# Two layers of attention on one core: one of four key tiles of the probabilities turned in blocks on VectorE and placed by DMA

## The chip, the cores and the metric

The kernel runs on one core of a Trainium2 chip. The metric is the device time of one execution in microseconds; the lower, the better. TensorE (PE) multiplies and transposes, VectorE (DVE), ScalarE (ACT) and GpSimd (POOL) work element by element, and the queue of SyncE (SP) issues nearly all DMA transfers.

## The reference, cut to what matters

Two transformer layers work on x of shape 4 x 512 x 128 (4 batches, 512 tokens, width 128), all in float32. Each layer has self-attention with 16 heads of width 64, cross-attention to 32 context tokens, and a feed-forward part, each behind a normalisation that is modulated by a condition. The first layer rotates queries and keys (rotary embedding). The part that the change touches is self-attention:

```python
sim = jnp.einsum('bhnd,bhmd->bhnm', q, k) * DH ** (-0.5)
a = jax.nn.softmax(sim, axis=-1)
o = jnp.einsum('bhnm,bhmd->bhnd', a, v)
```

## The kernel before

A unit is one batch in one layer; there are eight (`UNITS`), four of the first layer and then four of the second. In a unit the 16 heads are taken two by two, which makes 64 pairs `g` in all. For a pair, TensorE makes queries and keys (lines 862 to 864, each product in three matmuls of high and low parts), then for each of four tiles of 128 queries the scores of both heads against 512 keys (`score_rows`, line 983). VectorE takes the row maxima (line 1472) and ScalarE the exponentials with their sums (line 1225). The probabilities now lie with queries on the partitions; the product with the values needs keys there. So TensorE turns them: for each of four key tiles and two heads one group `t` of four 128x128 transposes (`turn_probs`, line 994) into one of three PSUM buffers (`pj_bank`), from where ScalarE copies each group to `probsT` (`tc`, line 1235). TensorE then multiplies by the values, four key tiles times two heads (`weigh`, line 1017), and VectorE multiplies by the reciprocals of the sums (`divide`, line 1490). The reciprocals are turned on TensorE (line 1002), copied by ScalarE to `r_row`, stored to device memory by SP (`rc`, line 718) and spread from there over the partitions (`rd`, line 726).

What else is done for a unit runs between its pairs: normalisations (root chains of small VectorE instructions, lines 67 to 84), values, the output projection (line 1031), cross-attention (its 32-wide blocks are transposed on VectorE, lines 1497 and 1516), and the feed-forward part.

Each engine works through its instructions in order. The order is written out by tables (`PAIR_TIMES`, `UNIT_TIMES`, `ONCE_TIMES`): every step has a time relative to its pair or unit, all steps are sorted by it, and every engine, and SP's queue, takes its own steps in that order. The times are only keys for sorting. Semaphores hold a step until what it needs is done.

In steady state of the second layer TensorE's order in a period is: keys and queries of the pair after next, scores of query tiles 2 and 3, the product with the values of the pair before, four groups of transposes, scores 0 and 1 of the next pair, the reciprocals, four groups of transposes, and then steps of the unit.

## Time and profile before

| what | value |
|---|---|
| median of 3 runs | 1169.11 us (1167.88 to 1169.44) |
| the profiled execution | 1169.53 us |
| its span, first to last instruction | 1167.7 us |
| TensorE, VectorE, ScalarE, GpSimd busy | 94%, 68%, 72%, 37% |
| mean granted clock of TensorE | 0.978 |

Busy times are sums over the profiled execution. The ends of matmuls are modelled, since they are pipelined: the step from one start to the next tells what a matmul costs.

### The profile page before, as it was taken

To read this page: it belongs to the slowest core of one execution; us is meant where nothing else is said; L and a number is where in the kernel's file an instruction comes from. 1 tells how busy PE (TensorE), PEld (TensorE's weight loads), DVE (VectorE), ACT (ScalarE), POOL (GpSimd) and SP (SyncE) were. 2 spreads that over 40 slices of the span, in tenths; PEclk is the share of its full clock that TensorE was granted. 3 is DMA by queue.
4 is the path that set the end of the run, shared out by engine and by line. 5 is a ranking of instruction groups with operands and counts; after the bars stand their busy time and mean duration, and the time that the engine had idled before them with its cause. 6 is when DMAs were issued, how large, how long until landed. Compare 5 with 4: busy or idle time off the path is not lost.

```text
span 1167.7 us, 20030 instructions
## 1 busy us (share of the span) xinstructions
PE 1097.2 (94%) x6910; PEld 743.2 (64%) x6910; DVE 792.4 (68%) x1625; ACT 837.8 (72%) x1951; POOL 428.1 (37%) x352
## 2 busy tenths in 40 slices
PE   3999999999999999999999989999999999999965
PEld 2667666666756667556665656766666676667454
DVE  7665748887588866889567774686748764685354
ACT  2888767778677786688866788688768778688601
POOL 1755347975389644996007200030002100030021
PEclk8999999999999999999999999999999999999977
DMA  7012320000000000011110117000100000000000
GB/s 199 28 60 92 101 73 28 27 21 19 20 19 20 28 19 19 10 28 37 44 39 29 31 43 100 20 28 19 28 20 28 20 20 22 17 19 19 28 1 9
DMA packets 48579, 41.82 MB, mean 36 GB/s; under 512 B 21216, under 2 KB 34400, under 8 KB 48480
## 3 DMA queue, kind: packets, MB, share of 16 engines
q1 hardware_dynamic: 47760, 39.24, 12.2%
q10 hardware_dynamic: 720, 1.31, 0.3%
q8 instruction: 56, 0.92, 0.3%
q14 instruction: 43, 0.35, 0.1%
HBM read 33.98 MB, written 6.55 MB: 35 GB/s over the span
## 4 chain that ended last, share of the span: by engine, by line
PE 75%; POOL 8%; DVE 8%; ACT 6%; issue 3%; DMA 0%; DVEq 0%; ACTq 0%; POOLq 0%
PE o_bank L1017 17%; PE pj_bank L994 16%; PE s_pair L983 15%; PE pj_bank L862 5%; PE pj_bank L1031 4%; PE pj_bank L864 4%; PE pj_bank L863 4%; POOL rot_b L795 3%; ACT arena L1225 3%; PE pj_bank L1065 3%; PE pj_bank L1081 2%; POOL cqT L797 2%; DVE rot_b L1449 1%; ACT arena L1235 1%; PE pj_bank L939 1%
## 5 line engine op out<-in xcount | busy, mean ns | idle before, releaser
L1472 DVE TENSOR_REDUCE negmax<-s_pair 128x2 f32<-128x1024 f32 x256 | 302.3, 1214 | 132.7 <-PE s_pair L983 132.2
L1225 ACT ACTIVATE arena<-s_pair,negmax 128x512 f32<-128x512 f32 x512 | 349.3, 704 | 48.4 <-DVE negmax L1472 47.7
L1235 ACT COPY arena<-pj_bank 128x512 f32<-128x512 f32 x512 | 266.5, 599 | 68.5 <-PE pj_bank L994 68.1
L994 PEld LDWEIGHTS pj_bank<-ident,arena 128*128 128x128 f32 x2048 | 223.8, 140 | 56.4 <-ACT arena L1225 42.0
L994 PE MATMUL pj_bank<-ident,arena 128*128 128x128 f32 x2048 | 256.2, 276 | 1.2 <-ACT arena L1225 0.4
L1017 PE MATMUL o_bank<-arena,v_sb 128*64 128x512 f32 x1024 | 235.2, 601 | 0.0
L795 POOL TENSOR_TENSOR rot_b<-rot_b,rope_cs 128x512 f32<-128x512 f32 x95 | 123.8, 1303 | 135.8 <-DVE rot_b L1449 135.4
L819 POOL TENSOR_TENSOR c_probs<-c_probs,c_negmax 128x512 f32<-128x512 f32 x32 | 34.1, 1066 | 368.0 <-DVE c_negmax L1501 368.0
L1017 PEld LDWEIGHTS o_bank<-arena,v_sb 128*64 128x64 f32 x1024 | 68.1, 137 | 133.7 <-issue 132.2
L983 PE MATMUL s_pair<-k_hi,q_hi 64*128 64x512 f32 x512 | 118.6, 452 | 12.1 <-DVE k_lo L1460 6.2
L1225 ACT ACTIVATION_READ_ACCUMULATOR arena<-s_pair,negmax 128x1 f32 x512 | 112.5, 220 | 0.0
L983 PE MATMUL s_pair<-k_lo,q_hi 64*128 64x512 f32 x512 | 103.9, 393 | 0.0
L983 PE MATMUL s_pair<-k_hi,q_lo 64*128 64x512 f32 x512 | 103.7, 393 | 0.0
L983 PEld LDWEIGHTS s_pair<-k_hi,q_hi 64*128 64x128 f32 x512 | 49.6, 185 | 55.7 <-ACT arena L1225 21.8
L797 POOL TENSOR_TENSOR rot_a<-rot_a,rot_b 128x512 f32<-128x512 f32 x63 | 81.1, 1287 | 4.9
L786 POOL TENSOR_TENSOR x_new<-x_new,bias_rows 128x512 f32<-128x512 f32 x16 | 20.5, 1282 | 158.4 <-DVE h_f L1415 158.4
L1449 DVE STREAM_SHUFFLE rot_b<-pj_bank 128x512 f32<-128x512 f32 x96 | 70.7, 737 | 0.0
L1490 DVE TENSOR_TENSOR oT<-o_bank,r_sb 128x512 f32<-128x512 f32 x64 | 43.3, 677 | 28.8 <-PE o_bank L1017 27.4
L1448 DVE TENSOR_TENSOR rot_a<-pj_bank,rope_cs 128x512 f32<-128x512 f32 x64 | 43.9, 687 | 22.9 <-PE pj_bank L864 21.1
L1199 ACT COPY v_sb<-pj_bank 128x512 f32<-128x512 f32 x64 | 38.6, 612 | 26.6 <-PE pj_bank L864 25.7
L983 PEld LDWEIGHTS s_pair<-k_lo,q_hi 64*128 64x128 f32 x512 | 50.0, 186 | 11.0
L983 PEld LDWEIGHTS s_pair<-k_hi,q_lo 64*128 64x128 f32 x512 | 50.2, 187 | 4.3
(176 smaller groups left out, 1676.5 us busy)
## 6 DMA issues: line engine op xcount, KB each, us to landing
r_sb<-r_s SPq DMA_DIRECT2D x128, 128.0 KB, 2.9
stage<-w SPq DMA_DIRECT2D x11, 256.0 KB, 3.0
vw_s<-x_new SPq DMA_DIRECT2D x8, 256.0 KB, 2.4
vw<-vw_s SPq DMA_DIRECT2D x32, 64.0 KB, 2.3
arena<-w ACTq DMA_DIRECT2D x5, 256.0 KB, 4.9
x_sb<-x SPq DMA_DIRECT2D x4, 256.0 KB, 3.2
cqT<-w SPq DMA_DIRECT2D x2, 512.0 KB, 9.9
wo<-w SPq DMA_DIRECT2D x2, 512.0 KB, 9.1
```

Of the source, the lines that this page charges most:

```text
L795: pool.tensor_tensor(swapped, swapped, rope_cs[:, 1, :], ALU.mult).then_inc(S["sin_mul"], 1)
L797: pool.tensor_tensor(out, out, swapped, ALU.add).then_inc(S["rope_add"], 1)
L862: pe.matmul(out, a_hi, b_hi, start=True, stop=False)
L863: pe.matmul(out, a_lo, b_hi, start=False, stop=False)
L864: return pe.matmul(out, a_hi, b_lo, start=False, stop=True)
L983: ins = pe.matmul(out[:, head, :], q[half(head), c, ts], k[half(head), c, :], start=(n == 0), stop=(n == 2))
L994: ins = pe.transpose(pj("t", g, i)[:, t * P:(t + 1) * P], probs[:, g % 2, t, head, kt * P:(kt + 1) * P], ident[:, :])
L1017: ins = pe.matmul(o_bank[half(head), :], v_sb[:, kt, h * DH:(h + 1) * DH], probsT[:, kt, head, :], start=(kt == 0), stop=(kt == KT - 1))
L1225: act.activation(probs[:, g % 2, t, head, :], scores("sm", g, t)[:, head, :], ACT.Exp, bias=negmax[:, g % 2, t, head:head + 1], accum_out= ...
L1235: act.copy(probsT[:, i // 2, i % 2, :], pj("t", g, i)).then_inc(S["pt_made"], 1)
L1449: dve.stream_shuffle(b2, bank_, SWAP).then_inc(S["rope_mul"], 1)
L1472: dve.tensor_reduce(negmax[:, g % 2, t, :], scores("sm", g, t)[:, :, :], AX_X, ALU.max, negate=True).then_inc(S["max_made"], 1)
```

## The change

Of the eight groups of transposes of a pair, the two of the last key tile (`KT - 1`) are taken from TensorE, and their two copies from ScalarE. In their place VectorE transposes this key tile in blocks of 32x32, in four instructions of 128x256 for a pair (`turn_blocks`: two query tiles and one head each). That leaves every block turned but on the wrong partitions. SP stores the result of each head to device memory in four transfers of 32 partitions (`spill_turned`), which put the blocks in place, and loads it back as the last tile of `probsT` in one transfer of 128 partitions (`load_turned`). The tokens of `probsT` are then in another order (32-blocks first), so ScalarE's remaining copies write in this order and the division reads in it. The product with the values waits for each head by itself, and for the last key tile for the load.

The probabilities of query tiles 0 and 1 keep two buffers (`probs_a`), those of tiles 2 and 3 have one (`probs_b`); `turned_b` has two. The tables of times are replaced throughout. In the second layer TensorE now does the scores 0 and 1 of the next pair right behind the product with the values, and then six groups of transposes in a row; in the first layer it does four groups, the queries of the pair after next, two groups, and then those scores. On VectorE the block transposes stand behind the row maxima of tiles 2 and 3 (and the lower halves of keys and queries in the second layer), ahead of the row maxima of the next pair. On SP the order in a period is: stores of head 0 (`bs`), stores of head 1, load of head 0 (`bl`), store of the reciprocals, load of head 1, spreading of the reciprocals. The normalisation of the context (`ctxn`) moves ahead of the first row maxima.

```diff
 PAIR_TIMES = {
     True: {
...
-        "t": (3.467, 3.668, 4.162, 4.825, 6.499, 6.5, 6.77, 7.35),
-        "tc": (3.599, 3.675, 3.792, 3.89, 4.844, 5.201, 5.473, 5.508),
...
+        "t": (1.796, 2.235, 2.281, 3.875, 4.72, 4.99),
+        "tc": (2.726, 2.963, 3.016, 3.501, 3.689, 4.988),
...
+        "b": (2.446, 3.519, 4.854, 7.942),
+        "bs": (1.317, 1.906),
+        "bl": (3.94, 7.887),
     },
     False: {
...
+        "sm": (-15.462, 0.282),
...
+        "t": (2.255, 2.717, 2.814, 3.96, 4.33, 4.736),
...
+        "b": (0.762, 2.265, 3.03, 5.022),
+        "bs": (-0.039, 2.862),
+        "bl": (4.484, 8.963),
...
-    ("ctxn",): (-3.647,),
+    ("ctxn",): (-16.295,),
...
-        arena = sb("arena", [P, 6 * QT, N])
-        probs = arena[:, 0:4 * QT, :].rearrange("p (s t h) n -> p s t h n", s=2, h=2)
-        probsT = arena[:, 4 * QT:6 * QT, :].rearrange("p (s h) n -> p s h n", h=2)
+        probs_a = sb("probs_a", [P, 2, QT // 2, 2, N])
+        probs_b = sb("probs_b", [P, QT // 2, 2, N])
+        probsT = sb("probsT", [P, KT, 2, N])
+        turned_b = sb("turned_b", [P, 2, 2, N])
...
+            def spill_turned(g, head):
+
+                sp.wait_ge(S["b_made"], at("b_made", "b", g, 2 + head))
+                if g >= 2:
+                    sp.wait_ge(b_in[head], 16 * (g - 1))
+                keys = turned_s[g % 2, head].rearrange("(c k) (b n) -> b k c n", k=BLK, n=P)
+                for b in range(QT):
+                    sp.dma_start(keys[b], turned_b[b * BLK:(b + 1) * BLK, g % 2, head, :].rearrange("k (c n) -> k c n", n=P)
+                                 ).then_inc(b_spilled[head], 16)
+
+            def load_turned(g, head):
+
+                sp.wait_ge(b_spilled[head], 16 * QT * (g + 1))
+                if g:
+                    sp.wait_ge(S["av_done"], at("av_done", "av", g - 1, KT - 1))
+                sp.dma_start(probsT[:, KT - 1, head, :], turned_s[g % 2, head]).then_inc(b_in[head], 16)
...
-                pe.wait_ge(S["pt_made"], at("pt_made", "tc", g, 2 * kt + 1))
                 for head in range(2):
+                    if kt < KT - 1:
+                        pe.wait_ge(S["pt_made"], at("pt_made", "tc", g, 2 * kt + head))
+                    else:
+                        pe.wait_ge(b_in[head], 16 * (g + 1))
...
-                if i == 0 and g >= 2:
-
-                    act.wait_ge(S["pj_full"], at("pj_full", "t", g - 2, 2 * KT - 1))
+                old = g - 2 if t < QT // 2 else g - 1
+                if old >= 0 and t in (0, QT // 2):
+
+                    act.wait_ge(S["pj_full"], at("pj_full", "t", old, 2 * (KT - 1 - 1) + head))
+                    act.wait_ge(S["b_made"], at("b_made", "b", old, t // (QT // 2) * 2 + head))
+                if g >= 2 and i == 0:
                     act.wait_ge(S["recip_made"], at("recip_made", "recip", g - 2))
...
-                act.copy(probsT[:, i // 2, i % 2, :], pj("t", g, i)).then_inc(S["pt_made"], 1)
+                act.copy(by_block(probsT[:, i // 2, i % 2, :]), pj("t", g, i).rearrange("p (t b n) -> p t b n", t=QT, n=BLK)
+                         ).then_inc(S["pt_made"], 1)
...
+            def turn_blocks(g, i):
+
+                tiles, head = i // 2, i % 2
+                dve.wait_ge(S["exp_made"], at("exp_made", "exp", g, 2 * (2 * tiles + 1) + head))
+                if g >= 2:
+                    dve.wait_ge(b_spilled[head], 16 * QT * (g - 1))
...
+                rows = probs_b[:, :, head, :] if tiles else probs_a[:, g % 2, :, head, :]
+                cs = slice(tiles * 2 * BLK, (tiles + 1) * 2 * BLK)
+                out = turned_b[:, g % 2, head, :].rearrange("p (c n) -> p c n", n=P)[:, :, cs]
+                dve.transpose(out.rearrange("p c (t n) -> p t c n", n=BLK),
+                              rows[:, :, (KT - 1) * P:].rearrange("p t (c n) -> p t c n", n=BLK)
+                              ).then_inc(S["b_made"], 1)
```

## Rows read from the trace of the kernel before

**Rows 1.** The page, busy us (share of the span) and instructions of each engine.

```profile
PE 1097.2 (94%) x6910; PEld 743.2 (64%) x6910; DVE 792.4 (68%) x1625; ACT 837.8 (72%) x1951; POOL 428.1 (37%) x352
```

**Rows 2.** Windows: us, busy us of each engine, granted clock, DMA share, GB/s.

```profile
100.00:600.00 500.00, 485.11 (x3089) 325.15 (x3086) 364.42 (x760) 371.95 (x865) 300.05 (x240) 0.99 0.11 33
600.00:1100.00 500.00, 490.08 (x3133) 329.47 (x3133) 331.18 (x643) 388.84 (x915) 69.03 (x60) 1.00 0.12 29
```

**Rows 3.** The page, the chain that ended last, by engine and by line.

```profile
PE 75%; POOL 8%; DVE 8%; ACT 6%; issue 3%; DMA 0%; DVEq 0%; ACTq 0%; POOLq 0%
PE o_bank L1017 17%; PE pj_bank L994 16%; PE s_pair L983 15%; PE pj_bank L862 5%; PE pj_bank L1031 4%; PE pj_bank L864 4%; PE pj_bank L863 4%; POOL rot_b L795 3%; ACT arena L1225 3%; PE pj_bank L1065 3%; PE pj_bank L1081 2%; POOL cqT L797 2%; DVE rot_b L1449 1%; ACT arena L1235 1%; PE pj_bank L939 1%
```

**Rows 4.** The chain in order of time: start, us, engine and line.

```profile
901.76 3.59 PE o_bank L1017 x16
905.35 1.92 PE pj_bank L994 x16
...
909.06 1.77 PE pj_bank L994 x16
...
914.80 0.23 PE pj_bank L863
```

**Rows 5.** Groups by line: count, busy us, mean ns, idle before, releaser.

```profile
L1235 ACT COPY arena<-pj_bank 128x512 f32<-128x512 f32 x512 | 266.5, 599 | 68.5 <-PE pj_bank L994 68.1
L994 PE MATMUL pj_bank<-ident,arena 128*128 128x128 f32 x2048 | 256.2, 276 | 1.2 <-ACT arena L1225 0.4 <-DVE rot_b L1449 0.3 <-DVE c_probs L1376 0.3
```

**Rows 6.** Groups by line, shapes kept apart.

```profile
L1516 DVE STREAM_TRANSPOSE c_probsT<-c_probs 128x512 f32<-128x512 f32 x16 | 11.0, 690 | 0.8 <-POOL c_probs L825 0.8
L1548 DVE TENSOR_TENSOR x_new<-pj_bank,x_new 128x512 f32<-128x512 f32 x16 | 11.0, 687 | 17.1 <-PE pj_bank L1065 11.8 <-PE pj_bank L1081 5.3
...
L1253 ACT COPY k_diag<-kc 64x256 f32<-64x256 f32 x8 | 3.3, 408 | 0.1
...
L1545 DVE TENSOR_TENSOR x_new<-s_pair,x_res 128x128 f32<-128x128 f32 x4 | 1.2, 292 | 6.6 <-PE s_pair L1031 6.6
```

**Rows 7.** Waits of VectorE from 100 to 600 us: total us, times, longest.

```profile
DVE negmax L1472 <- PE s_pair L983: 49.6, 27, 5.2
DVE x_new L1548 <- PE pj_bank L1031: 30.0, 4, 7.5
```

**Rows 8.** Waits of TensorE from 100 to 600 us.

```profile
PE pj_bank L862 <- DVE h_lo L1467: 6.1, 3, 2.0
```

**Rows 9.** TensorE in time: start, us, idle before and releaser.

```profile
406.32 0.51 PE L862 MATMUL pj_bank<-h_hi,f_hi 128*128 128x512 f32 x1 [2.02 <-DVE h_lo L1467]
```

**Rows 10.** Windows, the stretch behind that wait (PE, PEld, DVE, ACT, POOL, clock).

```profile
406.40:410.10 3.70, 3.70 (x9) 2.45 (x9) 2.25 (x11) 2.71 (x4) 3.54 (x4) 0.55 0.00 0
```

**Rows 11.** The lower halves by themselves: ns, shortest, median and longest.

```profile
L1467 DVE TENSOR_TENSOR h_lo<-h_f,h_hi x24: 674/692/1790, 13.4 to 1151.7; 128x512 fp32r<-128x512 f32 x24
```

**Rows 12.** The block transposes by themselves, the same columns.

```profile
L1516 DVE STREAM_TRANSPOSE c_probsT<-c_probs x16: 654/700/711, 218.8 to 1134.5; 128x512 f32<-128x512 f32 x16
```

**Rows 13.** The page, DMA issues: count, KB each, median us to landing.

```profile
stage<-w SPq DMA_DIRECT2D x11, 256.0 KB, 3.0
vw_s<-x_new SPq DMA_DIRECT2D x8, 256.0 KB, 2.4
vw<-vw_s SPq DMA_DIRECT2D x32, 64.0 KB, 2.3
```

**Rows 14.** Issues of one line on SP: ns that one occupies the queue.

```profile
L701 SPq DMA_DIRECT2D vw<-vw_s x32: 303/598/1333, 134.9 to 679.5; - x32
```

**Rows 15.** All engines in time: last exponential of a pair, product with the values.

```profile
905.09 0.21 ACT L1225 ACTIVATION_READ_ACCUMULATOR arena<-s_pair,negmax 128x1 f32 x1
...
917.49 3.65 PE L1017 MATMUL o_bank<-arena,v_sb 128*64 128x512 f32 x16
```

**Rows 16.** Waits of SP's queue over the span.

```profile
SPq L718 <- ACT r_row L1242: 698.0, 60, 20.0
```

**Rows 17.** TensorE in time at the start.

```profile
29.75 0.45 PE L884 MATMUL pj_bank<-ident,h_f 128*96 128x128 f32 x1 [3.56 <-DVE h_f L1367]
```

357 lines of the change are left out of this document (187 added, 170 removed).

## Prediction, made before the changed kernel had run

> **What bounds the kernel now.** I read the page's busy times first, then the same by stretch, then the chain that ended last, and then TensorE alone in time. TensorE is busy 94% of the span and no other engine is over 72% [rows 1]. By stretch it is idle 14.9 of 500 us while the first layer runs and 9.9 of 500 us in the second; VectorE is idle 136 and 169 us in the same stretches [rows 2]. The rest of its 70.5 us of idle time, 45.7, lies before 100 us and after 1100 us, where a single unit runs with little beside it. The chain that ended last runs through TensorE for 75% of its length, and the transposes of the probabilities (line 994) are 16% of it [rows 3]. In time, one pair of heads follows the next with no gap: 16 transposes take 1.92 us right behind the 16 products with the values (3.59 us), and the next 16 take 1.77 us right behind the small transpose of the reciprocals [rows 4]. The reader should see that these times are steps between starts; a single transpose is listed with 276 ns [rows 5] but the next one starts 0.11 us later. So a group that leaves TensorE's queue gives its 0.44 to 0.48 us back, provided that nothing else becomes late.
>
> **Transposes and copies removed.** Each of 64 pairs loses two of eight groups of four transposes on TensorE, and the two copies out of PSUM that followed them on ScalarE.
> - TensorE: 128 groups at 1.77/4 = 0.44 to 1.92/4 = 0.48 us make 56.6 to 61.4 us; I take 0.45, so -57.6 us. From below: a quarter of the 16% that line 994 has in the chain is 46.7 us [rows 3]. From above: a quarter of its 256.2 us of busy time is 64 us [rows 5].
> - ScalarE: 128 copies at 266.5/512 = 0.52 us [rows 5] are 67 us. ScalarE is not the bound (72%), so I count nothing.
> - The remaining copies write their 512 columns in pieces of 32. The nearest row is the ScalarE copy of 64x256 into pieces of 32, 408 ns against 599 for 512 columns [rows 6, 5]: (599 - 408)/256 = 0.75 ns a column, no sign of a price for pieces. The division now walks its three tiles in pieces as well; I take it as unchanged, 0 to 0.1 us for each of 64, on VectorE.
>
> **Block transposes added on VectorE.** Four instructions of 128x256 per pair, 256 in all. The trace has the same operation on 128x512 at 690 ns; an addition takes 687 ns for 512 columns and 292 for 128, so a column costs 1.03 ns and 256 columns should take 0.42 us [rows 6]. Bounds: half of 690, 0.35 us, if nothing is fixed, and 0.69 if the length does not matter: 90 to 177 us in all. I take 0.42 (shape and slope are both close), 108 us. 64 pairs over some 1070 us (the span less its start and its end) are 30 in each stretch of 500 us, and 30 x 4 x 0.42 = 50 us. Cover in the second layer: VectorE goes from 331 to 381 of about 473 us (81%) and keeps 92 us idle: nothing on the path. In the first layer it goes from 364 to 414 of about 473 us: 88%, idle 59 us where it was 136 [rows 2]. Its idle time there is mostly waits for scores and accumulators (49.6 and 30.0 us) [rows 7], so there is room, but a VectorE with half the slack is late more often. TensorE's waits for VectorE's lower halves in this stretch are 6.1 us in three waits [rows 8]. One that ends at 406.32 was 2.02 us long [rows 9], and behind it the granted clock was 0.55, about the lower of the two levels (1.2 of 2.4 GHz): nine matmuls took 3.70 us [rows 10] that at 0.23 each [rows 4] take 2.1. Such a wait costs 2.0 + 1.6 = 3.6 us. Two more of that kind are my price for the first layer: +7 us; ends 0 (slack enough) and +27 (the whole saving of 30 pairs at 0.9 us).
>
> A rule speaks here. In the traces an ordinary lower half on VectorE takes 692 ns in the median but 1790 at worst [rows 11], the transposes 711 at worst of 16 [rows 12]. The Trainium skill (SBUF — State Buffer, "SBUF: two separate sides") says that a VectorE instruction with two SBUF inputs, or in a two-port mode, and a GpSimd instruction exclude each other from one shared port pair for a whole instruction. By the rows the block transposes are not among those held up, and I count nothing. If they were, about half of the first layer's 128 (GpSimd is busy 60% there) would take 1.1 us longer, 70 us of VectorE, and the first layer would lose its whole saving; that is inside the first rival below.
>
> **The way through device memory.** Per pair SP issues eight stores of 64 KB (32 partitions, pieces of 512 bytes) and two loads of 256 KB beside three transfers of today. The nearest rows: the store of 256 KB lands in 2.4 us, the load of 64 KB in pieces of 512 bytes in 2.3, the load of 256 KB in 3.0 [rows 13]. One issue of the pieced load occupies SP 0.60 us in the median, 0.30 to 1.33 [rows 14]. So from the last block transpose of a head: four issues 2.4, landing 2.4, issue of the load about 0.5, landing 3.0, together 8.3 us; with issues of 0.30 it is 7.1 and with 1.33 it is 11.2. What it has: in the second layer the last exponential of a pair ends at 905.30, and the products that use this pair start at 917.49 [rows 15]; the fourth key tile's second head is the last eighth of them, 3.1 us later. That is 15.3 us, 14.4 when the period is shorter by 0.9. The block transposes of the second head stand on VectorE behind those of the first and two lower halves, up to 3 us. Slack 3 us or more: hidden, 0 us. SP is occupied about 10 x 0.55 + 1.4 = 7 of 15 us, so its queue holds. What stands behind a waiting instruction: the second store waits for the last block transpose, and behind it in SP's order stand the first load, the store of the reciprocals, the second load and the spreading of the reciprocals; the division waits for that last one, and TensorE's next products wait for the division, a period later. SP's long waits today are for the reciprocals, 698 us in 60 waits [rows 16], so it has had time. On VectorE the row maxima of the next pair stand behind the block transposes that wait for the last exponentials; in the new order these maxima are needed only after ScalarE's copies.
> At the very end nothing covers the way: the last pair's products would start about 4.5 us after its last exponential and reach the fourth tile after 7; the data come after 8.3 to 10: +1 us, ends 0 and +4.
>
> **The new order.** In the second layer TensorE now does the first scores of the next pair between the products and the transposes, and six groups in a row. That takes away the wait for the last exponential (the first 16 cost 1.92, not 1.77 us), 0.15 x 32 = 5 us, which the 0.45 above counts only in part; against it ScalarE's copies (0.52) are slower than TensorE's groups (0.44) with three buffers, some 0.2 us in six groups, 6 us. I set these against each other. At the start, the normalisation of the context moves ahead of the first row maxima on VectorE, whose chain step there is a wait for GpSimd and ScalarE; TensorE waited 3.56 us for it at 29.75 us [rows 17]. I take -2, ends -3.6 and 0. The second halves of the probabilities have one buffer instead of two: the exponentials wait for transposes that stand some 10 us ahead: 0.
>
> **Sum.** The profiled execution took 1169.5 us (span 1167.7 and 1.8 around it; 0.4 above the median of the runs). -57.6 + 7 + 1 - 2 = -51.6, so 1118 us. Its own range: 1102 (groups -64, first layer and end 0, start -3.6) to 1136 (groups -47, first layer +14).
>
> **Rivals.**
> - VectorE becomes the bound of the first layer. For it: 88% busy there, and the 59 us left contain waits that cannot all be moved. Against it: its largest waits are for TensorE, which come earlier with less work ahead. The first layer then stays as it is (its 30 x 0.9 = 27 us are lost where 7 are in the sum): 1138 us, and up to 1160 if a block transpose costs 0.69.
> - The data of the fourth key tile come late in every pair. Place: the wait of the seventh and eighth product, on the load. Price: whatever the way takes over 14.4 us less VectorE's delay, in each of 64 pairs. It decides from 51.6/64 = 0.8 us per pair. For it: SP's queue is in order and its loads stand behind waits of other heads; with issues at 1.33 us the way takes 11.2 and the slack is gone. Against it: the median issue, and 12 us of other products between. With 1.8 us late in each pair the sum is 1118 + 115, with 1 us 1118 + 64 = 1182 us: slower.
> - Nothing is gained, because TensorE is not really the bound: its busy time is modelled, and its weight loads are busy 64% [rows 1]. Against it: the unbroken sequence [rows 4]. Then the time stays at 1169. The Trainium skill (Perfetto Trace Analysis, "Identifying the Most-Contended Engine") says that matmul busy time is a poor measure of the room left and to use the busy share of weight loads; by that reading there is a third left, but it speaks of the distance to the peak, and here the queue itself is full.
> - More than the sum: the new order also closes waits of TensorE, whose 25 us of idle time between 100 and 1100 us could shrink by ten, and the first layer costs nothing: 1098 us.
>
> **How the numbers follow.** The likeliest case has 0.62, VectorE as the bound 0.15, late data 0.13, no gain 0.04, more gain 0.06. A measurement of this kernel can tell about 0.2% (2.3 us) from no change. Faster: 0.62 + 0.15 + 0.06 = 0.83; same 0.04; slower 0.13. The range takes in the likeliest case, the first rival to its upper end and part of the better case: 1100 to 1160 us, leaving out 0.13 + 0.04 and a little.
>
> **What would show it.** After the change the transposes on TensorE should number 1536 and be busy some 192 us; block transposes 256 at about 0.42 us; TensorE still 93% busy or more between 100 us and the last unit; VectorE near 88% in the first layer; stores and loads landing in 2.4 and 3.0 us, and no wait of TensorE for the load except at the end. It is wrong if TensorE's products wait for that load in many pairs, if block transposes take 0.6 us, or if TensorE's waits for VectorE in the first layer pass 20 us.

## The result: 20 us gained where 51 were forecast

The changed kernel takes 1149.19 us (median of 4 runs, 1149.01 to 1150.12) beside 1168.99 us of the kernel before on the same chip: 0.9834 of its time, 95% interval 0.9822 to 0.9846. The forecast was 1118 us. The direction was right; the gain is 19.8 us instead of 51.

The profile after, in the order in which the views were read before. The page's busy us, share of the span and instructions of each engine:

```profile
PE 1056.4 (92%) x6398; PEld 684.3 (60%) x6398; DVE 872.3 (76%) x1881; ACT 775.9 (68%) x1827; POOL 427.7 (37%) x352
```

The windows of the two layers (us, then busy us of TensorE, weight loads, VectorE, ScalarE and GpSimd, granted clock, DMA share, GB/s):

```profile
100.00:600.00 500.00, 469.51 (x2863) 298.90 (x2859) 405.65 (x872) 342.97 (x816) 297.67 (x238) 0.99 0.34 93
600.00:1100.00 500.00, 482.42 (x2965) 310.69 (x2965) 366.53 (x771) 360.91 (x849) 68.82 (x60) 0.99 0.37 94
```

Beside [rows 1]: TensorE lost 40.8 us of busy time, but the span only 19.4. Its idle time grew from 70.5 to 91.9 us, in the first stretch from 14.9 to 30.5 and in the second from 9.9 to 17.6 [rows 2]. The chain that ended last, by engine:

```profile
PE 61%; DVE 15%; POOL 12%; ACT 6%; issue 4%; DMA 1%; DVEq 0%; SPq 0%; ACTq 0%
```

TensorE had 75% of it [rows 3]; VectorE and GpSimd now have 27% between them. The mechanism itself does what was forecast. The groups of VectorE's block transposes, and from the page the products with values and the new transfers (count, KB each, us to landing):

```profile
L1552 DVE STREAM_TRANSPOSE turned_b<-probs_b 128x256 f32<-128x256 f32 x128 | 52.1, 417 | 10.3 <-ACT probs_b L1270 10.1 <-issue 0.2
L1552 DVE STREAM_TRANSPOSE turned_b<-probs_a 128x256 f32<-128x256 f32 x128 | 50.6, 421 | 0.1
```

```profile
L1060 PE MATMUL o_bank<-probsT,v_sb 128*64 128x512 f32 x1024 | 238.3, 605 | 0.2 <-DMA probsT<-turned_s 0.2
...
turned_s<-turned_b SPq DMA_DIRECT2D x512, 64.0 KB, 1.8
probsT<-turned_s SPq DMA_DIRECT2D x128, 256.0 KB, 2.7
```

A block transpose takes 0.42 us as forecast, the transfers land sooner than the nearest rows [rows 13], and TensorE's products waited for a load 0.2 us in the whole run. TensorE's waits for VectorE's lower halves fell from 6.1 us [rows 8] to 1.3 in the first layer, and all its waits for VectorE there from 12.0 to 8.6. But its largest wait between 100 and 600 us (total, times, longest) is now that of the scores for exponentials. Before:

```profile
PE s_pair L983 <- ACT arena L1225: 0.9, 3, 0.3
```

After:

```profile
PE s_pair L1023 <- ACT probs_a L1270: 17.6, 18, 2.8
...
PE pj_bank L902 <- DVE h_lo L1513: 1.3, 5, 0.4
```

A second measure is used below: the length of a unit, from the first product with values of its first pair to the same of the next unit, read from TensorE's records. Units 1 to 3 belong to the first layer (the steps of the unit before run between their pairs), 5 and 6 wholly to the second. The removed groups are 8 x 0.9 = 7.2 us of a unit. Each ratio is to the kernel before as it ran beside that kernel (medians 1167.89 to 1169.67 us).

| kernel | us, median | ratio to before (95%) | unit 1 | unit 5 |
|---|---|---|---|---|
| before | 1168.99 | | 140.6 | 129.4 |
| after | 1149.19 | 0.9834 (0.9822 to 0.9846) | 141.0 | 126.8 |
| removal alone, old order | 1126.71 | 0.9646 (0.9631 to 0.9660) | 138.0 | 121.7 |
| removal alone, new order | 1147.29 | 0.9826 (0.9809 to 0.9842) | 140.0 | 126.6 |
| mechanism, old order | 1195.12 | 1.0219 (1.0193 to 1.0245) | 142.2 | 130.1 |
| new order, no mechanism | 1236.23 | 1.0570 (1.0554 to 1.0585) | 152.1 | 136.8 |

So the first layer gained nothing in units 1 and 2 (140.6 to 141.0, 140.6 to 140.5) and 0.8 us in unit 3, and the second 2.6 us a unit. Unit 0, with no steps of a unit before it, gained 6.3 us (132.5 to 126.2). The runs of this table are told next.

### The profile page after: what moved, and what is told of

It is laid out like the page before. It is cut to its first block, busy times and chain, and to the rows that moved or that the text cites. A ratio compares the mean times of both kernels' runs of the same rounds, so it can differ in the third digit from the quotient of the medians.

```text
span 1148.3 us, 20404 instructions
## 1 busy us (share of the span) xinstructions
PE 1056.4 (92%) x6398; PEld 684.3 (60%) x6398; DVE 872.3 (76%) x1881; ACT 775.9 (68%) x1827; POOL 427.7 (37%) x352
## 4 chain that ended last, share of the span: by engine, by line
PE 61%; DVE 15%; POOL 12%; ACT 6%; issue 4%; DMA 1%; DVEq 0%; SPq 0%; ACTq 0%
PE o_bank L1060 14%; PE s_pair L1023 13%; PE pj_bank L1034 9%; PE pj_bank L902 5%; POOL rot_b L835 5%; PE pj_bank L1074 4%; PE pj_bank L903 4%; PE pj_bank L904 4%; DVE negmax L1518 4%; POOL cqT L837 3%; PE pj_bank L1108 3%; PE pj_bank L1124 3%; POOL rot_a L837 2%; ACT probs_a L1270 2%; ACT probsT L1280 2%
## 5 line engine op out<-in xcount | busy, mean ns | idle before, releaser
L1280 ACT COPY probsT<-pj_bank 128x512 f32<-128x512 f32 x384 | 202.6, 600 | 132.4 <-PE pj_bank L1034 132.0
L1060 PE MATMUL o_bank<-probsT,v_sb 128*64 128x512 f32 x1024 | 238.3, 605 | 0.2 <-DMA probsT<-turned_s 0.2
L1270 ACT ACTIVATE probs_b<-s_pair,negmax 128x512 f32<-128x512 f32 x256 | 172.9, 688 | 66.8 <-DVE negmax L1518 66.4
L1270 ACT ACTIVATE probs_a<-s_pair,negmax 128x512 f32<-128x512 f32 x256 | 174.2, 687 | 13.7 <-DVE negmax L1518 12.3
L1034 PE MATMUL pj_bank<-ident,probs_a 128*128 128x128 f32 x768 | 155.2, 284 | 4.6 <-DVE rot_b L1495 1.8
L1060 PEld LDWEIGHTS o_bank<-probsT,v_sb 128*64 128x64 f32 x1024 | 68.8, 138 | 137.2 <-issue 135.6
L1034 PE MATMUL pj_bank<-ident,probs_b 128*128 128x128 f32 x768 | 146.6, 273 | 0.0
L1034 PEld LDWEIGHTS pj_bank<-ident,probs_a 128*128 128x128 f32 x768 | 87.9, 140 | 59.2 <-ACT probs_b L1270 22.3
L1034 PEld LDWEIGHTS pj_bank<-ident,probs_b 128*128 128x128 f32 x768 | 95.9, 141 | 0.0
L837 POOL TENSOR_TENSOR rot_a<-rot_a,rot_b 128x512 f32<-128x512 f32 x63 | 80.5, 1278 | 4.9
L1552 DVE STREAM_TRANSPOSE turned_b<-probs_b 128x256 f32<-128x256 f32 x128 | 52.1, 417 | 10.3 <-ACT probs_b L1270 10.1
```

The costliest lines, as they stand in the source:

```text
L837: pool.tensor_tensor(out, out, swapped, ALU.add).then_inc(S["rope_add"], 1)
L1034: ins = pe.transpose(pj("t", g, i)[:, t * P:(t + 1) * P], prob_rows(g, t)[:, head, kt * P:(kt + 1) * P], ident[:, :])
L1060: ins = pe.matmul(o_bank[half(head), :], v_sb[:, kt, h * DH:(h + 1) * DH], probsT[:, kt, head, :], start=(kt == 0), stop=(kt == KT - 1))
L1270: act.activation(prob_rows(g, t)[:, head, :], scores("sm", g, t)[:, head, :], ACT.Exp, bias=negmax[:, g % 2, t, head:head + 1], accum_out= ...
L1280: act.copy(by_block(probsT[:, i // 2, i % 2, :]), pj("t", g, i).rearrange("p (t b n) -> p t b n", t=QT, n=BLK)).then_inc(S["pt_made"], 1)
L1552: dve.transpose(out.rearrange("p c (t n) -> p t c n", n=BLK), rows[:, :, (KT - 1) * P:].rearrange("p t (c n) -> p t c n", n=BLK)).then_inc ...
```

## Experiment 1: is it the work on VectorE?

Theory A, the first rival of the prediction, says that VectorE's longer queue makes row maxima, exponentials and scores late in the first layer. The block transposes were made short, and then doubled.

```diff
+                some = slice(0, 2 if g < 2 else 1), slice(0, 4 if g < 2 else 1)
-                dve.transpose(out..., rows[:, :, (KT - 1) * P:]...)
+                dve.transpose(out...[:, some[0], some[1], :], rows[:, :, (KT - 1) * P:]...[:, some[0], some[1], :])
```

> Edit: the same 256 block transposes, but each turns 32 columns instead of 256 (from the third pair on; the first two pairs are whole), so that most of the fourth key tile is left from earlier pairs. All orders, waits and transfers stay. It gives VectorE some 0.25 us x 4 = 1 us per pair back (from 0.42 us for 256 columns and 0.69 for 512, 32 columns should take about 0.18). Theory A (in the first layer VectorE's queue makes row maxima, and so exponentials and scores, late): units 1 to 3 of the first layer, 141 us each now, get 3 to 7 us shorter, and the whole 10 to 25 us; the second layer, 127 us a unit, by less than 1 us. Rival B (the new order on TensorE costs what the transposes gave, whatever VectorE does): nothing moves by more than 3 us. Rival C (ScalarE's copies and the three PSUM buffers hold TensorE in both layers): nothing moves.

```diff
+                dve.transpose(again[:, i % 2, :]..., rows[:, :, (KT - 1) * P:]...).then_inc(again_made, 1)
                 dve.transpose(out..., rows[:, :, (KT - 1) * P:]...).then_inc(S["b_made"], 1)
```

> Edit: each block transpose is done once more ahead of itself, into a spare tile, so that VectorE has 256 more instructions of 0.42 us, 1.7 us more per pair; all else stays. Theory A: the first layer has no slack left on VectorE, so its units grow by most of 8 x 1.7 = 13 us each, 30 to 50 us in all, while the second layer (VectorE busy 73% there) grows by less than 2 us a unit. Rivals B and C: the first layer grows by less than 10 us in all, since VectorE is idle 19% of it.

Short: 1147.18 us (0.9817, 0.9793 to 0.9841), a transpose of 32 columns taking 188 ns; unit 1 140.1, unit 5 126.7. Theory A as stated falls: with half the price gone at most 2 us came back, and the interval overlaps that of the changed kernel. Double: 1184.30 us (1.0128, 1.0111 to 1.0145), unit 1 143.6, unit 5 131.3. Of some 13 us more work on VectorE in a unit, units 1 to 3 grew by 2.6, 3.0 and 6.2 us and the second layer by 4.5 us a unit. So VectorE still had room for most of it, in both layers alike. Theory A had nearly all of it come out in the first layer and under 2 us a unit in the second; its sum for the whole (30 to 50 us, measured 35) came out in other places than it said. The first layer's growth is also just over the 10 us that rivals B and C allowed.

## Experiment 2: order and mechanism apart

The change has three parts: less work on TensorE, the new way for the fourth key tile, and new tables of times. Four kernels take them apart. The first keeps the old tables (with `b`, `bs`, `bl` put in, and two old times changed at the start), the second the new tables with all eight groups.

```diff
 PAIR_TIMES True, old tables
-        "t": (3.467, 3.668, 4.162, 4.825, 6.499, 6.5, 6.77, 7.35),
+        "t": (3.467, 3.668, 4.162, 4.825, 6.499, 6.5),
...
+        "b": (2.446, 3.519, 4.854, 7.942),
+        "bs": (1.317, 1.906),
+        "bl": (3.94, 7.887),
```

> Edit: the tables of times from before the change, with the seventh and eighth group of transposes and their copies taken out and the block transposes, stores and loads put in; a weight's lower half and the last folded keys had to move by a few us at the start, since others now wait for them in VectorE's queue. It keeps the mechanism and drops the new order. Rival B (the new order costs the gain): faster than 1149 us by 10 us or more. Theory A with the second layer's step as I see it (six groups in a row cost 0.4 us of a pair behind the reciprocals): the first layer no better than now or worse (VectorE has the same work), the second layer within 3 us a unit of now; 1140 to 1165 us in all.

```diff
 PAIR_TIMES False, new tables
-        "t": (2.255, 2.717, 2.814, 3.96, 4.33, 4.736),
+        "t": (2.255, 2.717, 2.814, 3.96, 4.33, 4.736, 4.9, 5.1),
```

> Edit: the tables of times of the changed kernel, but all eight groups of transposes on TensorE as before, the last two right behind the other six; no block transposes, no stores and loads of them. It keeps the new order and drops the mechanism. Theory A: the first layer stays near 141 us a unit or gets shorter only by its order, and the whole lies within 10 us of the 1169 us before. Rival B: 1180 us or more, since the order's cost of some 25 us shows by itself.

The mechanism in the old order takes 1195.12 us, slower than either theory had it; the new order with all groups on TensorE 1236.23 us, on the side of rival B. The block transposes make the old order worse than no change, and the new order is poor for eight groups: the two belong together, and these runs don't price either. The next two leave the mechanism out altogether; the first in the new order, the second in the old, with this edit and two groups and copies less.

```diff
-                                    probsT[:, kt, head, :], start=(kt == 0), stop=(kt == KT - 1))
+                                    probsT[:, min(kt, KT - 2), head, :], start=(kt == 0), stop=(kt == KT - 1))
```

> Edit: the changed kernel and its order without the block transposes, stores and loads; the products of the fourth key tile read the turned probabilities of the third, so the fourth key tile is left out. What is left is the removal of two groups and two copies in a pair, in the new order, free of any price. Theory F (the saving is lost in the order on TensorE, the mechanism itself is hidden): 1140 to 1149 us, first-layer units 139 to 141 us. Rival G (the mechanism's work on VectorE and SP costs what was lost): 1115 to 1125 us, first-layer units 134 to 136 us.

> Edit: the kernel before and its order without the seventh and eighth group of transposes and their copies; the products of the fourth key tile read the turned probabilities of the third, so the fourth key tile is left out. It is the saving of the prediction's first term in the order that it was read from. The prediction's sum would give 1169 - 58 = 1111 us, units of the first layer 133.5 us and of the second 122 us. Theory D (the groups behind the scores of tiles 0 and 1 cover their maxima and exponentials): the first layer gets back less than half, 137 to 140 us a unit, the second 122 to 125 us; 1120 to 1140 us.

Removal alone gives 1168.34 - 1126.71 = 41.6 us in the old order and 21.1 in the new one. Theory F holds and rival G falls: with 1149.19 us for the whole change the mechanism costs 1.9 us in the new order (1 us by the ratios, whose intervals overlap, so it is not told from nothing), and the new order 1147.29 - 1126.71 = 20.6 us. These 20.6 us take in what came with it: one buffer instead of two for the second halves of the probabilities, and copies and a division that walk in pieces. No sign of a price for these is in the traces: a copy takes 600 ns for 599, a division 658 for 684 in the median, and of the 66.8 us that ScalarE stood idle ahead of the exponentials into that one buffer, 66.4 were waits for row maxima. In the old order the mechanism costs 1195.12 - 1126.71 = 68.4 us. There TensorE's waits read (total, times, longest):

```profile
PE pj_bank L902 <- DVE h_lo L1513: 20.7, 10, 3.7
PE pj_bank L979 <- DVE h_f L1461: 14.3, 7, 4.9
PE pj_bank L902 <- DVE rot_b L1495: 7.4, 10, 1.1
PE o_bank L1060 <- DMA probsT<-turned_s: 6.9, 5, 3.3
```

With block transposes in the old queue VectorE's normalisations and rotations come late, and here the products do wait for the load. This is one placement of the block transposes in the old tables; that none would do better is not shown.

Where the new order costs: in pairs 40 to 61 (second layer) the steps from each start to the next, summed by kind, take 346.3 us in the new order and 332.3 in the old, both with six groups and no mechanism. Of these 14.0 us the step that begins with the reciprocals' small group has 7.9 (10.3 for 2.4), values 1.6, keys 1.4, the feed-forward's `up` 1.3. In the first layer the two orders lie closer, 140.0 and 138.0 us in unit 1, and even the old one gives only 2.6 of 7.2 us. The same sums over unit 1 say where the rest went: with removal in the old order the transposes' steps fall from 30.8 to 22.4 us, but the steps that begin with the last product of a query, key or value tile (line 864) grow from 14.1 to 19.0: behind them TensorE waits for VectorE's rotations and lower halves. In the changed kernel the transposes fall to 25.4, the scores' steps grow from 26.8 to 30.1 and those of the products with the values from 28.6 to 29.7.

## Experiment 3: the second layer's six groups in a row

In time, TensorE's first and last groups of a pair and what follows (a second-layer pair of the changed kernel), and then ScalarE's copies:

```profile
956.43 0.44 PE L1034 MATMUL pj_bank<-ident,probs_a 128*128 128x128 f32 x2
...
958.25 0.43 PE L1034 MATMUL pj_bank<-ident,probs_a 128*128 128x128 f32 x2
958.52 0.38 PE L1034 MATMUL pj_bank<-ident,probs_b 128*128 128x128 f32 x2
958.74 0.43 PE L1034 MATMUL pj_bank<-ident,probs_a 128*128 128x128 f32 x2
959.01 0.38 PE L1034 MATMUL pj_bank<-ident,probs_b 128*128 128x128 f32 x2
959.32 0.27 PE L1042 MATMUL pj_bank<-ident,recips 128*8 128x128 f32 x1
959.81 0.47 PE L902 MATMUL pj_bank<-v_w_hi,h_hi 128*128 128x512 f32 x1 [0.22 <-ACT probsT L1280]
```

```profile
957.12 3.03 ACT L1280 COPY probsT<-pj_bank 128x512 f32<-128x512 f32 x6 [2.65 <-PE pj_bank L1034]
```

The six groups take 959.32 - 956.43 = 2.89 us and the copies, which start 0.69 us later, 3.03. Groups five and six and the reciprocals, 0.11 us of work, hold the three buffers, so the values wait for the copy of the fifth group. Four edits moved one or the other (`split` also takes the scores out of the list of steps that stay together).

```diff
 second_between             -        "sm": (-15.462, 0.282),
                            +        "sm": (-13.4, 0.282),
 split, both layers         -        "sm": (-10.055, 0.26),
                            +        "sm": (-12.6, -10.055, 0.26, 0.261),
                            -        "sm": (-15.462, 0.282),
                            +        "sm": (-15.462, -12.2, 0.282, 0.283),
 r_later                    -        "r": (5.638,),   "rc": (6.127,),
                            +        "r": (11.0,),    "rc": (11.1,),
 r_between                  +        "sm": (-12.9, 0.282),  "recip": (2.9,),  "r": (4.15,),  "rc": (3.4,),
```

> Edit, second layer only: the scores of query tiles 0 and 1 of the next pair move from ahead of the six groups of transposes to between the third and the fourth. Theory E (ScalarE's copies of 0.52 us against groups of 0.44 us with three PSUM buffers make the step behind six groups in a row wait: the reciprocals' step grew from 0.11 to 0.48 us a pair): that step falls back to under 0.2 us, and half of the growth of the steps behind it; units of the second layer get 2 to 3 us shorter, less 0.15 us a pair if the first group waits for the last exponential: 1139 to 1146 us. Rival: the step only shows a wait that another step takes over: within 2 us of 1149 us.

> Edit: the scores of query tiles 0 and 1 of the next pair are taken apart. First layer: tile 0 moves from behind the sixth group to ahead of the fifth. Second layer: tile 0 stays ahead of the six groups, tile 1 moves between the sixth group and the reciprocals. Putting both between the third and fourth group left the reciprocals' step in the second layer as it was (10.1 us for 10.5 in 22 pairs), so theory E falls in that form; E2: the reciprocals' small group takes one of three PSUM buffers right behind the last group, and the step behind it must wait for the copy of the fifth. E2: the reciprocals' step falls from 0.48 to under 0.2 us a pair; the first group waits for the last exponential by up to 0.2 us; second-layer units 1 to 3 us shorter. Theory D: first-layer units 1 to 3 us shorter, since the first exponentials can come 0.4 us or more earlier. In all 1135 to 1145 us. Rival: both are only passed on to other steps, and nothing moves by more than 2 us.

> Edit, second layer only: the small group of the reciprocals on TensorE, and its copy on ScalarE, move from right behind the six groups to behind the steps of the unit that follow and behind the next pair's first exponentials. Theory E2 (this tiny group takes one of the three PSUM buffers right behind the last group, so that the step behind it must wait for ScalarE's copy of the fifth group): the step of the reciprocals, 10.5 us in 22 pairs, falls to 2 to 6 us (where no step of a unit stands in between, it stays), units of the second layer get 1 to 2.5 us shorter, the whole 4 to 10 us. Rival: ScalarE's copies hold TensorE whatever stands behind the groups, the wait appears at another step, within 2 us of 1149.

> Edit, second layer only: TensorE's old arrangement of a period inside the new tables: four groups of transposes, the scores of tiles 0 and 1 of the next pair, the reciprocals, two groups; VectorE makes the reciprocals ahead of the last two block transposes, ScalarE copies them behind the fourth group's copy. Removal alone gave units of 121.7 us in the old order and 126.6 in the new. Theory F2 (the place of the scores and of the reciprocals between the groups is what the old order gains): units of 122 to 125 us, the whole 7 to 18 us faster than 1149. Rival (the run with the scores behind three groups, 131.3 us a unit, shows it: later scores make row maxima late in a VectorE queue that now also holds the block transposes): units of 129 us or more, the whole slower by 8 us or more.

| kernel | us, median | ratio to before (95%) | unit 1 | unit 5 | reciprocals' step, 22 pairs |
|---|---|---|---|---|---|
| after | 1149.19 | 0.9834 (0.9822 to 0.9846) | 141.0 | 126.8 | 10.5 |
| second_between | 1166.74 | 0.9978 (0.9965 to 0.9990) | 140.7 | 131.3 | 10.1 |
| split | 1193.60 | 1.0217 (1.0202 to 1.0232) | 147.2 | 132.0 | 3.7 |
| r_later | 1184.58 | 1.0138 (1.0104 to 1.0171) | 142.0 | 136.8 | 10.1 |
| r_between | 1174.33 | 1.0055 (1.0040 to 1.0070) | 141.0 | 133.6 | 2.4 |

Theory E (two halves of three groups) falls: the step stays at 10.1. Its later form holds as far as the step goes: with scores or two groups between the reciprocals and the groups ahead, it falls to 3.7 and 2.4 us, the latter the old order's value. In r_later it was to fall to 2 to 6 us and stayed at 10.1. And no unit of the second layer got shorter: each of the four missed the time it was to give, and r_between came out where its rival had it (units of 129 us or more). In r_between the same 22 pairs' transposes rose from 63.0 to 86.1 us; one such wait (TensorE, in time):

```profile
906.10 0.38 PE L1034 MATMUL pj_bank<-ident,probs_b 128*128 128x128 f32 x2
907.57 0.44 PE L1034 MATMUL pj_bank<-ident,probs_a 128*128 128x128 f32 x2 [1.09 <-ACT probsT L1280]
```

and in r_later the reciprocals held their buffer until ScalarE, which did the exponentials first, had copied them:

```profile
PE pj_bank L902 <- ACT r_row L1288: 18.0, 13, 2.5
```

So where the second layer's 4.9 us a unit go is shown (behind the six groups, and in small waits at the steps after), that they could be had back with the mechanism in place is not: each edit passed the wait on to another user of the three buffers or of the in-order queues (in second_between the transposes' steps rose from 63.0 to 73.4 us, in split the scores' from 73.6 to 80.5).

## Experiment 4: the first layer's scores

Theory D: four groups less stand between a pair's first and second scores, so that the row maximum (1.2 us) and two exponentials (1.3 us) between them are no longer covered. Theory A2 puts it down to their place in VectorE's and ScalarE's queues.

```diff
 queues    +        "max": (-8.62, -8.61, -0.914, -0.584),   "exp": (-9.9, -9.89, -9.88, -9.87, ...),
 between   +        "sm": (-14.0, 0.26),   "max": (-10.8, -10.4, ...),   "exp": (-10.04, -10.03, -10.02, -10.01, ...),
 ahead     +        "sm": (-15.3, 0.26),   and the rest as in between
```

> Edit, first layer only: TensorE's order stays. On VectorE the row maxima of query tiles 0 and 1 of the next pair move ahead, right behind the rotation of the queries, and on ScalarE their four exponentials move right behind the copy of the reciprocals, ahead of the GELUs and other steps of a unit. Halving the block transposes gave 2 us, so theory A (VectorE has too much to do) is given up in that form; it is left as A2: the place of the maxima and exponentials in the two queues makes them late. A2: most of the waits of the scores for exponentials (17.6 us between 180 and 590 us) go, units 1 to 3 get 4 to 7 us shorter, the whole 12 to 22 us. Theory D (cover: TensorE now has only some 3 us of work between the scores of tiles 0 and 1 and those of tiles 2 and 3, which reuse the same two buffers, and a row maximum and two exponentials take 1.2 + 1.3 us; before, four more groups of transposes stood in between): only the 2.8 us wait behind the GELUs goes, once in a unit, 6 to 9 us in all.

> Edit, first layer only: the scores of query tiles 0 and 1 of the next pair move ahead on TensorE, from behind the sixth group of transposes to between the third and the fourth, with their row maxima and exponentials moved ahead by as much. Three groups (1.4 us) and the queries of the pair after next (0.8 us) then stand between them and the scores of tiles 2 and 3 as well. Theory D (cover): the waits for exponentials of tiles 0 and 1 go (17.6 us between 180 and 590 us), with the slow clock behind the long ones; units 1 to 3 get 5 to 8 us shorter, the whole 15 to 24 us: 1125 to 1135 us. A2 (place in the queues of VectorE and ScalarE): no better than the run that moves the maxima and exponentials alone, within 3 us.

> Edit, first layer only: the same as the run with the scores between the third and fourth group, but they stand ahead of all six groups, right behind the products with the values, as the changed kernel does it in the second layer. Theory D: 15 to 24 us faster than 1149 us; against the run with the scores in between it covers the last exponential (a first group waits for it), but has four groups in a row over three PSUM buffers, which I expect to cost up to 0.3 us a pair: within 8 us of that run, either way.

All three are far slower: 1200.58 us (1.0274, 1.0248 to 1.0300), 1260.13 (1.0779, 1.0762 to 1.0796) and 1324.01 (1.1323, 1.1296 to 1.1350), unit 1 at 154.0, 169.6 and 188.1 us. They decide nothing between the theories, since new waits outweigh the old. In `queues` the scores' wait did go (17.6 to 1.9 us), and waits for VectorE's lower halves rose from 1.3 to 16.4. In `ahead`, between 100 and 600 us:

```profile
PE s_pair L1023 <- POOL k_lo L853: 54.5, 23, 5.5
PE pj_bank L1042 <- DVE rot_b L1495: 31.4, 15, 3.8
```

The scores now wait for the keys' lower halves, which GpSimd makes. So GpSimd is the next suspect.

## Experiment 5: what holds the first layer

The chain that ended last, in order of time, in a first-layer unit of the changed kernel (start us, us, what):

```profile
326.71 1.64 POOL rot_b L835
328.42 1.28 POOL rot_a L837
329.71 1.28 POOL rot_b L835
...
337.50 1.24 POOL q_lo L853
338.75 1.25 POOL k_lo L853
...
370.05 1.25 POOL rot_b L835
371.37 1.27 POOL cqT L837
```

For 47 us the chain never leaves GpSimd: it has its part in rotating the pairs' queries and keys and in their lower halves and, in this third of a unit, in rotating all eight chunks of the cross-attention's queries. The window of that stretch:

```profile
326.70:373.70 47.00, 42.89 (x236) 23.72 (x234) 42.84 (x81) 30.99 (x77) 45.88 (x38) 1.00 0.30 78
```

GpSimd is busy 45.9 of 47.0 us, TensorE 42.9. The same stretch of the kernel before, a window that was not read for the prediction:

```profile
338.40:389.60 51.20, 49.57 (x295) 30.58 (x296) 42.37 (x74) 37.84 (x92) 47.30 (x40) 1.00 0.07 22
```

There TensorE (49.6 of 51.2) and GpSimd (47.3) were both nearly full. The chain of the kernel before already ran through GpSimd for some 26 of these 51 us, in two pieces:

```profile
338.45 1.28 POOL rot_b L795
...
356.34 1.10 POOL cqT L797
...
366.28 1.29 POOL k_lo L813
...
372.50 0.57 POOL cqT L797
```

With removal alone in the old order, without any block transposes, GpSimd is full and TensorE is not, as in the changed kernel, and the chain stays on GpSimd there:

```profile
325.00:372.00 47.00, 42.99 (x239) 24.54 (x238) 39.26 (x69) 32.26 (x80) 45.77 (x39) 1.00 0.05 18
```

So this bound does not come from the new order or from the mechanism. A second place is once a unit at the GELUs. ScalarE in time, changed kernel:

```profile
396.67 1.28 ACT L1317 ACT_TABLE_LOAD   x1
397.96 1.27 ACT L1317 ACTIVATE cqT<-pj_bank,cols 128x512 f32<-128x512 f32 x2
399.12 1.35 ACT L1317 ACTIVATE c_probs<-pj_bank,cols 128x512 f32<-128x512 f32 x2
400.48 1.28 ACT L1270 ACT_TABLE_LOAD   x1
401.78 0.69 ACT L1270 ACTIVATE probs_a<-s_pair,negmax 128x512 f32<-128x512 f32 x1
```

Two table loads and four GELUs stand ahead of four exponentials, of which the row maxima, 2.32 us for two from 397.66 on, were there by 400.0 us; the scores behind them waited 2.84 us (1.42 without the table loads):

```profile
403.28 0.61 PE L1023 MATMUL s_pair<-k_hi,q_hi 64*128 64x512 f32 x2 [2.84 <-ACT probs_a L1270]
```

Each suspect was eased by itself, GpSimd's in the kernel before as well, and then three together.

```diff
 half_max          +  ...scores("sm", g, t)[:, :, 0:N // 2 if g < B * PAIRS else N]...
 no_table          +  ...ACT.Gelu if li else ACT.Exp...
 pool_half, both   +  n = N // 2 if step[0] == "rot_cq" else N
                   +  pool.tensor_tensor(swapped[:, 0:n], swapped[:, 0:n], rope_cs[:, 1, 0:n], ALU.mult)...
                   +  pool.tensor_tensor(out[:, 0:n], out[:, 0:n], swapped[:, 0:n], ALU.add)...
```

> Edit, first layer only: the row maxima are taken over the first 256 of 512 keys (1.2 us should become 0.65), so the exponentials' bias leaves the other half of the keys out; all orders stay. Theory D: the time from scores of tile 0 to its exponentials gets 0.55 us shorter; of the 17.6 us of waits for exponentials between 180 and 590 us only the three of 2.8 us behind the GELUs stay, units 1 to 3 get 2 to 4 us shorter, the whole 8 to 16 us. Rival B (the order costs the gain in other ways): under 4 us in all, as with the shorter block transposes.

> Edit, first layer only: the GELU of the feed-forward part is replaced by an exponential, so that function is left out of the computation; ScalarE then needs no load of another function table (1.28 us there and 1.28 us back, in the trace of the changed kernel). Orders stay. Theory H (in the new order ScalarE does the four GELUs and both table loads ahead of the next pair's first four exponentials, and the scores of tiles 2 and 3 wait 2.84 us for these, once in a unit): this wait falls to under 0.6 us and the slow clock behind it goes, units 1 to 3 and the one that crosses into the second layer get 3 to 4.5 us shorter, 10 to 16 us in all: 1133 to 1140 us. Rival: the chain through the normalisation is late anyway, and the next step waits instead: under 5 us.

> Edit to the changed kernel, first layer only: GpSimd's two instructions in each rotation of the cross-attention's queries work on 256 of 512 columns, so half of each rotation is left out; all orders stay. In the changed kernel GpSimd works without a gap for some 47 us of each unit of 141 us (45.9 of 47.0 us busy, 16 of the 35 instructions are these), while TensorE is busy 42.9 of these 47 us; the chain that ended last runs through GpSimd there. Theory P (in a third of each first-layer unit GpSimd sets the pace, so that work taken from TensorE there gives nothing): the 16 instructions lose some 0.6 us each, the stretch shrinks towards TensorE's and VectorE's 43 us, units 1 to 3 get 2.5 to 4 us shorter, the whole 8 to 12 us: 1137 to 1141 us. Rival (the dense stretch of GpSimd is only what TensorE's order feeds it): under 3 us in all, as with the shorter block transposes and row maxima.

> The same edit to the kernel before, as the control: half of each rotation of the cross-attention's queries is left out on GpSimd. There GpSimd is busy 47.3 of 51.2 us in that stretch, and TensorE 49.6 of 51.2. Theory P: TensorE is full as well, so units 1 to 3 get shorter by at most 1.5 us each, the whole by 0 to 4 us; the gap between the two kernels grows by 5 us or more. Rival: both get the same, so GpSimd has nothing to do with the lost saving.

> Edit to the changed kernel, first layer only: three earlier edits together (half of each rotation of the cross-attention's queries left out on GpSimd, row maxima over half of the keys, the GELU replaced by an exponential without table loads). Each of the last two alone gave 2 to 4 us. Theory: the first layer has one bound behind another, GpSimd for a third of a unit, then exponentials behind row maxima and behind GELUs; with all three eased, units 1 to 3 fall to 133 to 136 us (141 less the 7.2 us of TensorE's work that was removed), the whole to 1122 to 1132 us. Rival (something else in the order holds the first layer): the three together give no more than their sum, units of 138 us or more.

| kernel | us, median | ratio to before (95%) | units 1, 2, 3 |
|---|---|---|---|
| after | 1149.19 | 0.9834 (0.9822 to 0.9846) | 141.0, 140.5, 138.6 |
| half_max | 1145.45 | 0.9806 (0.9791 to 0.9821) | 140.5, 140.0, 138.7 |
| no_table | 1147.13 | 0.9822 (0.9806 to 0.9839) | 141.0, 139.9, 138.2 |
| pool_half | 1145.43 | 0.9806 (0.9788 to 0.9825) | 139.0, 139.5, 138.0 |
| three | 1132.76 | 0.9694 (0.9677 to 0.9710) | 136.0, 136.0, 134.7 |
| pool_half_before | 1168.75 | 0.9996 (0.9986 to 1.0005) | 139.8, 139.8, 139.4 |

One at a time they give 2 to 4 us, less than each theory expected; half_max and no_table came out where their rivals had them, and no_table's interval overlaps that of the changed kernel. Easing GpSimd gives the kernel before nothing and the changed kernel 3.8 us (units 2.0, 1.0 and 0.6), and the chain of that stretch then runs through TensorE and VectorE; the difference is small, its interval meets that of the changed kernel, and the gap between the two kernels grew by less than the 5 us that theory P asked for. Together they give 16.4 us, where their sum is 3.7 + 2.1 + 3.8 = 9.6, so the rival that allowed no more than the sum falls: the unit falls by 5.0, 4.5 and 3.9 of the 7.2 us that were taken from TensorE. So the first layer has bounds one behind another, GpSimd for a third of a unit, then row maxima and exponentials behind GELUs; easing one shows the next. The forecast of 133 to 136 us a unit was just met, that of the whole (1122 to 1132) just missed. Only GpSimd was eased in the kernel before as well. What the three together would give it was not run; TensorE is idle there for 14.9 of 500 us, some 4 us a unit, so by estimate not much more than that could come back by filling its gaps.

## Why the prediction was wrong, by its own steps

- **Transposes removed, -57.6.** In the old order removal alone gives -41.6. The term is right in the second layer (129.4 to 121.7 is 0.96 us a pair, for 0.9 forecast) and in unit 0 (132.5 to 126.1), which has no steps of a unit before it. It is wrong in units 1 to 3, which give 2.6, 3.5 and 1.7 of 7.2 us: the assumption that TensorE sets the pace there failed. In a third of each such unit GpSimd is full (45.8 of 47 us with removal alone); what holds the rest of the unit in that order is argued from the waits for VectorE and not isolated by a run. The rows that should have warned were in the second and third group: GpSimd busy 300 of 500 us [rows 2], an average that hides the stretch in which it is full, and 8% of the whole chain [rows 3], but 26 of 51 us of it in that stretch.
- **First layer, +7, VectorE late.** The mechanism was mis-stated. VectorE was to be 88% busy there and to hold TensorE up twice more with its lower halves; it is 81% busy (405.65 of 500 us), these waits fell from 6.1 to 1.3 us, and halving its new work gave at most 2 us. What grew is the scores' wait for exponentials, 0.9 to 17.6 us, a wait that the prediction did not price. The first rival's size (the first layer's saving lost, 1138 us) is nearer than the forecast, but its cause is not what the runs show.
- **The new order, set at 0.** This step failed most: 20.6 us. The six groups in a row were priced at 6 us and set against 5 for a wait that goes; the step behind them alone costs 7.9 us in 22 pairs, and small waits at later steps 6.1. The 5 us against it did not come: in these 22 pairs the transposes' steps take 63.0 us in the new order and 62.5 in the old. The price of a copy against a group (0.52 to 0.44) was right, but it was summed over the six groups and not followed to the next two users of the three buffers.
- **Way through device memory, 0, and block transposes, hidden.** Right in the order that was made for them: 1.9 us for both, not told from nothing, 417 to 421 ns a transpose, 1.8 and 2.7 us to landing, 0.2 us of waiting for a load. The rival of late data did not come to pass here; in the old order it did in part (6.9 us in five waits).
- **A rule on the shared port.** The longest of 256 block transposes took 448 ns, and 445 in the stretch from 326.7 to 373.7 us, where GpSimd is full; so none was held up, as the prediction had counted. The Trainium skill (SBUF — State Buffer, "SBUF: two separate sides") says that a GpSimd instruction and a VectorE instruction in a two-port mode, or with two SBUF inputs, block one another on a shared pair of ports; that these transposes, with one input, were not held up agrees with it.
- **Start -2 and end +1.** The sizes are right within a us, the reasons are not, so this is in part luck. The first product with values starts at 50.0 us for 52.2, but 51.1 with removal alone in the old order, so half of it belongs to the first term. The wait named for it (3.56 us) grew to 6.92, and takes in the next one: the wait of the first scores for the keys' lower half fell from 6.20 to 0.24. From the last pair's products to the end of the span it is 63.1 us for 61.7, but those products waited only 0.15 us for the load; with removal alone in the new order, without any load, it is 62.9. What grew there is the wait for the division, 0.79 to 1.64 us.
- **The sum** by measured terms: -41.6 + 20.6 + 1.9 = -19.1 us, for -19.8 measured. The three are differences along one line of kernels, so that they add up is no test; the 0.65 us left are the difference between two medians of the kernel before. Of what was promised, 16 us do not come even with removal alone in the old order (13.8 of them in units 1 to 3), and 20.6 went into the order. The prediction's own range ended at 1136 us because it took +14 for a first layer whose end it had put at +27, and left out the end's +4; with these ends its terms reach 1153. Not settled: whether an order exists that hides the mechanism at less than 20.6 us.
- **The signs it named** came out well while the time did not: 1536 transposes on TensorE busy for 201 us (192 forecast), TensorE 95% busy between 100 and 1100 us, block transposes at 0.42 us, no wait for the load in many pairs, waits for VectorE of 8.6 us in the first layer, under 20. Only VectorE's share there missed (81% for 88). None of them watched the other engines' full stretches or the steps behind the six groups.

## What to carry to other kernels

An engine that is 94% busy and fills 75% of the chain need not set the pace in every stretch: here another was full in a third of each first-layer unit. Count the others in windows as short as one phase of the work before multiplying a saving by the number of times it occurs. When a change comes with a new order, run the saving alone in both orders: here the order cost as much as the whole change gained, and the mechanism, in the order made for it, nothing that could be told (68.4 us in the old one). In these in-order queues over three shared buffers, each wait that was removed by moving steps showed up again at another step, so judge an edit by the length of the period, not by the wait.

## What was not expected of the hardware

- GpSimd's elementwise addition on 128x512 takes 1276 ns and on 128x256 733 (pool_half): about 0.19 us are fixed, so halving its width saved 43%.
- A block transpose of 32 columns takes 188 ns (short) and one of 256 columns 417, some 1.02 ns a column over 0.16 us that are fixed.
- GELU among exponentials costs ScalarE 1.28 us for a function table each way, as long as two GELUs.
